# Absorbing products placed as two products of 64 output rows on the two column halves of the array

**Profile.** One profiled execution on the slowest core, in us unless ns is written; L12 is line 12 of the kernel. 1 busy time (PEld: TensorE's weight loads), 2 busy tenths in 40 slices (PEclk: granted clock), 3 DMA queues, 4 the chain that ended last, 5 costly groups with the idle time before them and its releaser, 6 DMA issues. The chain is left out here.

```text
span 2363.8 us, 34547 instructions
## 1 busy us (share of the span) xinstructions
PE 2266.8 (96%) x12754; PEld 1795.5 (76%) x12754; DVE 1449.7 (61%) x2536; ACT 926.6 (39%) x1887; POOL 985.5 (42%) x825
## 2 busy tenths in 40 slices
PE   6889999999999999599999999999999999979998
PEld 5657777777777777488888888888888888854554
DVE  6767777777766677444444445444444544549886
ACT  3332222222211111144444444444444444439996
POOL 1336666656655455422222212222222222119998
PEclk8899999999999999899999999999999999989999
DMA  4312333333211111371122112111211221111111
GB/s 129 95 48 82 96 88 89 90 83 83 65 58 63 55 48 45 106 254 43 39 54 53 32 51 55 53 30 53 54 36 46 54 54 31 32 49 36 64 63 50
DMA packets 168738, 154.21 MB, mean 65 GB/s; under 512 B 101960, under 2 KB 141438, under 8 KB 167678
## 3 DMA queue, kind: packets, MB, share of 16 engines
q1 hardware_dynamic: 166462, 143.62, 21.8%
q0 software_dynamic: 2112, 8.39, 1.0%
HBM read 95.31 MB, written 56.66 MB: 64 GB/s over the span
## 5 line engine op out<-in xcount | busy, mean ns | idle before, releaser
L370 POOL TENSOR_TENSOR rope<-rope,rope_sin 128x448 f32<-128x448 f32 x384 | 435.0, 1147 | 455.3 <-DVE rope_sin L656 378.3
L858 POOL TENSOR_TENSOR q_parts<-QC,q_parts 128x448 fp32r<-128x448 f32 x128 | 147.4, 1153 | 832.5 <-ACT q_parts L994 832.5
L1001 ACT ACTIVATE ctx_n<-bank,r_sum 112x128 f32<-112x128 f32 x512 | 160.0, 363 | 621.3 <-DVE r_sum L1062 621.3
L927 PE MATMUL bank<-kv_sb,probs 125*112 125x129 f32 x3072 | 387.5, 275 | 0.0
L927 PEld LDWEIGHTS bank<-kv_sb,probs 125*112 125x112 f32 x3072 | 364.0, 176 | 5.7
L653 DVE TENSOR_TENSOR rope<-bank,cos_q_sb 128x448 f32<-128x448 f32 x384 | 236.5, 616 | 129.0 <-PE bank L449 128.2
L449 PE MATMUL bank<-rope,A 128*128 128x448 f32 x768 | 312.0, 542 | 1.3 <-issue 1.3
L1046 DVE TENSOR_REDUCE top<-bank 125x448 bf16<-125x1344 f32 x128 | 198.9, 1554 | 147.4 <-PE bank L900 147.2
L1066 DVE TENSOR_TENSOR ctx_parts<-bank,ctx_parts 128x448 fp32r<-128x448 f32 x128 | 80.0, 625 | 330.9 <-ACT ctx_parts L1015 330.9
L537 ACT COPY absorbed<-bank 128x448 f32<-128x448 f32 x128 | 68.2, 533 | 422.6 <-PE bank L449 422.6
L950 PE MATMUL bank<-Wvo,ctx_parts 128*112 128x512 f32 x512 | 231.9, 453 | 0.0
(11 more groups left out here) (145 smaller groups left out, 4182.3 us busy)
## 6 DMA issues: line engine op xcount, KB each, us to landing
absorbed_scratch<-absorbed SPq DMA_DIRECT2D x128, 224.0 KB, 2.0
QC<-absorbed_scratch SPq DMA_DIRECT2D x32, 896.0 KB, 6.4
wvo_scratch<-wvo_parts SPq DMA_DIRECT2D x16, 512.0 KB, 5.3
rows_then_weights<-in_L_ffn_w SPq DMA_DIRECT2D x8, 1024.0 KB, 5.4
Wvo<-wvo_scratch POOLq DMA_DIRECT2D x4, 2048.0 KB, 19.0
rows_then_weights<-in_x SPq DMA_DIRECT2D x32, 224.0 KB, 2.7
x_res<-in_x SPq DMA_DIRECT2D x32, 224.0 KB, 3.2
x_scratch<-x_rows SPq DMA_DIRECT2D x32, 224.0 KB, 2.2
```

The costliest lines, as they stand in the source:

```text
L370: nc.gpsimd.tensor_tensor(rope[:, v % 2, j, :], rope[:, v % 2, j, :], rope_sin[:, j, :], ALU.add).then_inc(summed, 1)
L927: mm = nc.tensor.matmul(ctx_out(e)[:, u, :], probs[:, n % 2, j, a:a + S], kv_sb[:, b % 2, j, :], start=(j == 0), stop=(j == LJ - 1), skip_ ...
```

**Old kernel.**

- time, median of 2 runs: 2363.0 us (2361.45 to 2364.55)
- the profiled execution: time: 2365.88 us
- the profiled execution: span: 2363.8 us
- mean granted clock of TensorE: 0.982
- TensorE busy with matmuls: 2266.8 us, 96%
- weight loads (PEld): 1795.5 us, 76%
- VectorE busy: 1449.7 us, 61%
- GpSimd busy: 985.5 us, 42%
- ScalarE busy: 926.6 us, 39%
- absorbing matmuls, busy: 312.0 us, 768 records

**Reference program.**

```python
q_hk  = (layernorm(x) @ Wq.T).reshape(32, 112, 16, 128)
q_big = rope(einsum('bshk,hkq->bshq', q_hk, w_kc_q))      # 384 wide
q_r   = einsum('bshq,hqr->bhsr', q_big, W_qr)             # 64 wide
k_r   = einsum('bld,hdr->bhlr', kv_r, W_kr)               # kv_r: 32 x 375 x 128
scores = einsum('bhsr,bhlr->bhsl', q_r, k_r)
...
```

**Modification.** Each of the three matmuls of a unit is made as two, for columns 0 to 63 and 64 to 127 of `A`. Their outputs are rows 0 to 63 and 64 to 127 of the same PSUM bank, and `tile_position` places them on the two column halves of the array. The moving operand is the same 128 rows by 448 columns for both. The semaphore is raised by the last of the six.

```diff
             for m, j in enumerate(ORDER):
                 pe.wait_ge(summed, v * 3 + (m + 1))
-                mm = nc.tensor.matmul(bank[:, 7, 0:GT], A[:, h % HR, j, :], rope[:, v % 2, j, :], start=(m == 0), stop=(m == 2))
+                for c in (0, DC // 2):
+                    mm = nc.tensor.matmul(bank[c:c + DC // 2, 7, 0:GT], A[:, h % HR, j, c:c + DC // 2], rope[:, v % 2, j, :],
+                                          start=(m == 0), stop=(m == 2), tile_position=(0, c))
             mm.then_inc(eff_made, 1)
```

**After the run.** New time over old: 1.0156, so slower.

The kernel with the change took 2398.99 us (median of 2 runs, 2398.71 to 2399.26) against 2363.0 us: a ratio of 1.0156, 95% interval 1.0131 to 1.018. It is 36 us slower. The prediction was 2455 us with a range from 2400 to 2690, so the direction was right and the time lies just under the range. The ratio is within 2%, an outcome to which the prediction gave a chance of 0.13.

What follows compares the result with a forecast made beforehand. The prediction took the projection to be bound by TensorE and summed 2363 + 48 (seventh slot) + 51 (changes between full and half array) - 7 (waits at the start) = 2455 us, range 2400 to 2690 us.

Steps and rivals of the forecast that it cites:

- TensorE bounds the projection and the end moves with it: Mid-projection, 450 to 650 us: TensorE is busy without a gap, so absorbing products' gain or loss passes almost whole into the end.
- Nothing is gained by narrower weights: Absorbing products: the 0.375 us per record is FP32 streaming of 448 columns, which a narrower weight does not shorten.
- the rival of 2305 us: Absorbing products: halves overlap entirely, records stream in 0.30 us, saving 58 us; faster by over 2% had chance 0.05.
- The two halves run beside each other: Absorbing products of each unit: likeliest case, the twelve half-array records overlap in program order.
- In program order the pairs fill seven slots instead of six, 48 us: Absorbing products: order a a b b fills seven slots, 0.375 us more a unit, 48 us over 128 units.
- Each change of shape exposes a weight load and a little more, 0.2 us, 51 us in all: Changes between full and half array, twice a unit: 0.2 us each, 0.4 us a unit, 51 us in all.
- The start gives some 7 us back: Units at the start: some wait for others anyway, which takes some 7 us off the added time.
- The rival of halves that do not overlap: Absorbing products: twelve slots, 2.25 us more a unit, 288 us, about 2690 us with exposed loads; chance one in three.

**Why the prediction was right in direction and 56 us too high.**

The main cause of the measured 36 us (2398.99 against 2363.0) is the change of array shape: in every unit TensorE goes once from matmuls on the whole array to matmuls on half of it and once back, and around each change it has a short stretch without work and a weight load that nothing covers, together 0.34 us a unit. With only one of the three products halved, so with the same two changes of shape and a third of the halved work, the kernel took 2400.96 us, as long as with all three (2398.99 us). With the first and last absorbing product halved and the middle one whole, so four changes a unit, the kernel took 2446.47 us, 82 us over before.

- **TensorE bounds the projection and the end moves with it: right.** The last copy of a unit's result to `absorbed` came 32.9 us later and the span ended 33.4 us later; the stages behind took the same time within 0.5 us.
- **Nothing is gained by narrower weights: right.** The trace shows an FP32 matmul as two records. Absorbing records came 0.375 us apart before, and pairs of them 0.375 us apart after, each still streaming 448 columns at the full granted clock of 1.00, the 2.4 GHz level. The loads became shorter (in the mean 136 ns against 191), but they had been hidden. This also rules out the rival of 2305 us, in which a record at half width streams in 0.30 us.
- **The two halves run beside each other: right.** 1536 records were busy for 317.2 us, 768 for 312.0 us.
- **In program order the pairs fill seven slots instead of six, 48 us: this is the step that failed.** A slot is the 0.375 us that one record streams. The prediction held that starts keep the program's order, so that each half would wait a slot for the other. But the twelve records took 2.48 us where six had taken 2.42: the two halves started together in all six slots, and there was no seventh. With the three products of one half issued ahead of the three of the other, strict order would have needed eleven slots; the kernel took 2500.03 us and its twelve matmuls eight slots, 3.28 us, the second half starting ahead of three matmuls of the first. The Trainium skill, TensorE: Matmul & The Clock Gate, Part 3 (Packing small matmuls), says that matmuls start and end in program order. In that run the starts differ from it (703.63 on the second half, 704.00 for the next one of the first), and the measurement decides.
- **Each change of shape exposes a weight load and a little more, 0.2 us, 51 us in all: right in mechanism, somewhat high.** A unit between long products paid 0.34 us (3.00 against 2.66): 0.14 us going in, where the loads have 64 columns, and 0.20 us coming out, where they have 128. Where a short transpose followed, the exit cost 0.11 us. At 0.34 us throughout it would be 44 us; the copies of `absorbed` from the 16th unit (206.4 us before, 204.0 us after) to the last are 772.3 us apart before and 807.7 us after, 0.32 us a unit.
- **The start gives some 7 us back: right in size, its cause shown only in part.** From the first copy to the 16th it took 148.9 us before and 145.9 us after, where 15 units at 0.34 us more would have made 154.0 us: 8 us were given back. TensorE waits there for other engines (23 us of the 150 us from 55 to 205 us before, 21 us after), so there is room for it. But the granted clock of that stretch was also 0.98 where it had been 0.93, and executions of the same kernel before differ by as much: their spans went from 2359.8 us at a mean clock of 0.986 to 2366.6 us at 0.982. With four changes a unit the clock of the stretch was 0.95 and 6.5 us were given back. No run separates the two.
- Without the seventh slot, the predicted sum would have been 2363 + 51 - 7 = 2407 us, and with 0.34 us a unit for the changes of shape 2363 + 44 - 7 = 2400 us. So the miss of 56 us is the 48 us of the seventh slot and some 8 us of the changes of shape. The rival of halves that do not overlap, with a chance of one in three and 2690 us, is excluded by the 0.375 us between pairs.

**What to carry to other kernels.**

Here, splitting an FP32 product of 448 moving columns over the two column halves neither shortened nor lengthened its stream, as long as the two halves of a product were issued one right after the other. With the three products of one half issued ahead of the three of the other, the same work took 101 us longer. What it cost was the change of shape, 0.34 us for the way in and out between long matmuls. So count changes of shape, not products, and keep products of one shape together. In the profile, look for a weight load that no longer starts under the matmul ahead of it.

**What the runs showed of the hardware that was not expected.**

Matmuls on different column halves can start out of the program's order. With the three products of the first half issued ahead of those of the second, the second half began in the third of eight slots, at 703.63, before the first half's load for its third block (704.00) and ahead of three of its matmuls. Why it began there and not earlier stays open.

A small product is not small in time: four columns through the whole array, ahead of the absorbing products of each unit, cost 26.9 us over 128 units, 0.21 us each: two of the absorbing weight loads, each normally hidden behind a long matmul, ran one behind the other in 0.30 us.
